# One square sum per tile, the first row maxima and query in halves, two weight sums on VectorE, and new orders of work in a two-layer gated cross-attention kernel

## The diff under test

The first row maximum and its transposed subtraction of tile 0 are in two halves (in both layers). The first query product of tile 0 goes to two banks and is copied in two halves, and the second half of the scores waits for the second. One square sum over 1024 columns of the gelu output takes the place of two over 512. Two of the four pieces of the second weight's absolute sum are made by VectorE. The front has nine fillers for eleven, two later fillers of two and one and one in layer 1 are gone, and the order of calls is new on every engine.

```diff
...
         self.layer, self.t, self.banks, self.x_in = layer, t, banks, x_in
         self.score_bank = (0, 1, 2, 3)
+        self.q_parts = C if layer == t == 0 else 1
+        self.q_before = before.q_parts if before else 0
+        self.parts = 2 if t in (0,) else 1
...
-        self.minus_maxT = sb(n + "minus_maxT", [H, P], BF16)
+        self.minus_maxT = [sb(n + f"minus_maxT{i}", [H // self.parts, P], BF16) for i in range(self.parts)]
...
+        def q_bank(a, o):
+            return banks[1][o][:, 0:P] if a.q_parts == C else a.banks[1][:, o * P:(o + 1) * P]
...
                 pe.wait_ge(a.s_xT, a.nth(1))
                 for o in range(C):
                     for k in range(C):
-                        mm = pe.matmul(a.banks[1][:, o * P:(o + 1) * P], wq[a.layer][:, k, o * P:(o + 1) * P],
+                        mm = pe.matmul(q_bank(a, o), wq[a.layer][:, k, o * P:(o + 1) * P],
                                        a.xT[:, k, :], start=(k == 0), stop=(k == C - 1))
-                mm.then_inc(a.s_q_psum, 1)
+                    if o >= C - a.q_parts:
+                        mm.then_inc(a.s_q_psum, 1)
...
-                pe.wait_ge(a.s_qT, a.nth(1))
+                pe.wait_ge(a.s_qT, a.q_before + 1)
                 if a.t == 0:
                     pe.wait_ge(s_k[a.layer], C)
                 if a.layer != a.t:
                     pe.wait_ge(s_v[a.layer], 2)
                 for o in range(C):
+                    if 0 < o < a.q_parts:
+                        pe.wait_ge(a.s_qT, o + 1)
                     for g in range(STRIPES):
                         rows = slice(g * STRIPE, (g + 1) * STRIPE)
                         pe.matmul(all_scores[a.t][:, g, o * SK:(o + 1) * SK], a.qT[rows, o, :],
...
                                   start=(o == 0), stop=(o == C - 1), skip_group_check=True,
                                   tile_position=(g * STRIPE, 0)).then_inc(a.s_scores, 1)
-            def max_turn(a):
-
-                pe.wait_ge(a.s_max, a.nth(1))
-                pe.matmul(a.banks[0][0:H, SW:SW + P], a.row_max[:, :], ident, start=False, stop=True,
+            def max_turn(a, i=0):
+                n = H // a.parts
+                pe.wait_ge(a.s_max, a.nth(i + 1, a.parts))
+                pe.matmul(a.banks[2 * i][0:n, SW:SW + P], a.row_max[:, i * n:(i + 1) * n], ident, start=False, stop=True,
                           skip_group_check=True).then_inc(a.s_maxT_psum, 1)
             def subtract_max(a, half):
+                i = half * (a.parts - 1)
+                n = H // a.parts
+                if half < a.parts:
+                    pe.wait_ge(a.s_maxT, a.nth(half + 1, a.parts))
                 if half == 0:
-                    pe.wait_ge(a.s_maxT, a.nth(1))
                     if a.layer == 0 and a.t == 0:
                         pe.wait_ge(s_head_ones, 1)
                 for g in range(2 * half, 2 * half + 2):
-                    mm = pe.matmul(all_scores[a.t][:, g, :], a.minus_maxT[:, :],
-                                   head_ones[:, g, :, :, :].rearrange("h o j k -> h (o j k)"),
+                    mm = pe.matmul(all_scores[a.t][:, g, :], a.minus_maxT[i][:, :],
+                                   head_ones[0:n, g - 2 * i, :, :, :].rearrange("h o j k -> h (o j k)"),
                                    start=False, stop=True, skip_group_check=True)
...
             pe.wait_ge(s_fixed, 1)
-            keep_warm(11, banks[1][1])
+            keep_warm(9, banks[1][1])
             query_turn(A0[0])
             keys(0, [banks[1][2 + o][:, 0:KEYS] for o in range(C)])
             query(A0[0])
             scores(A0[0])
+            query_turn(A0[1])
             values(0, banks[1][3])
-            query_turn(A0[1])
             gate_rows()
-            max_turn(A0[0])
+            max_turn(A0[0], 0)
+            max_turn(A0[0], 1)
+            subtract_max(A0[0], 0)
+            subtract_max(A0[0], 1)
             value_rows(0, 0, banks[1][2])
-            subtract_max(A0[0], 0)
             value_rows(0, 1, banks[1][3])
-            subtract_max(A0[0], 1)
             query(A0[1])
+            scores(A0[1])
             probs_turn(A0[0], 0)
             probs_turn(A0[0], 1)
             probs_turn(A0[0], 2)
-            scores(A0[1])
+            max_turn(A0[1])
             weigh_high(A0[0], 0)
-            pe.wait_ge(A0[0].s_probsT_low, 2)
-            keep_warm(2, banks[0][1])
+            subtract_max(A0[1], 0)
             weigh_high(A0[0], 1)
+            subtract_max(A0[1], 1)
+            weight_sum(0, banks[0][2][:, D:D + SUMS[0]])
             weigh_low(A0[0], 0)
             weigh_high(A0[0], 2)
             weigh_low(A0[0], 1)
             weigh_low(A0[0], 2)
-            weight_sum(0, banks[0][2][:, D:D + PIECES])
-            max_turn(A0[1])
-            heads_turn(A0[0])
-            subtract_max(A0[1], 0)
-            subtract_max(A0[1], 1)
-            keep_warm(1, banks[0][1])
-            attn_out(A0[0])
             probs_turn(A0[1], 0)
             probs_turn(A0[1], 1)
             probs_turn(A0[1], 2)
-            weight_sum(1, banks[0][3][:, D:D + PIECES])
-            keys(1, [banks[0][3][:, o * KEYS:(o + 1) * KEYS] for o in range(C)])
+            heads_turn(A0[0])
+            keep_warm(1, banks[0][1])
+            weight_sum(1, banks[0][3][:, D:D + SUMS[1]])
             weigh_high(A0[1], 0)
             weigh_high(A0[1], 1)
             weigh_low(A0[1], 0)
             weigh_high(A0[1], 2)
             weigh_low(A0[1], 1)
             weigh_low(A0[1], 2)
-            ff_turn(FF[0])
+            attn_out(A0[0])
             heads_turn(A0[1])
             query_means(banks[1][3][:, D:2 * D])
             attn_out(A0[1])
+            ff_turn(FF[0])
+            values(1, banks[1][3][:, 0:D])
+            hidden(FF[0], 0)
             over_turn(FF[0])
-            hidden(FF[0], 0)
             hidden(FF[0], 1)
+            ff_turn(FF[1])
             hidden_bias(FF[0])
-            ff_turn(FF[1])
-            values(1, banks[1][3][:, 0:D])
             over_turn(FF[1])
+            hidden(FF[1], 1)
             hidden(FF[1], 0)
-            hidden(FF[1], 1)
             hidden_bias(FF[1])
+            keys(1, [banks[0][3][:, o * KEYS:(o + 1) * KEYS] for o in range(C)])
             hidden_turn(FF[0], 0)
             hidden_turn(FF[0], 1)
             value_rows(1, 0, banks[0][3])
...
             def query(a):
-                act.wait_ge(a.s_q_psum, a.nth(1))
+                act.wait_ge(a.s_q_psum, a.q_before + 1)
                 copy(a.qT[:, :, :].rearrange("p c s -> p (c s)"), a.banks[1][:, 0:D]).then_inc(a.s_qT, 1)
-            def max_turned(a):
-
-                act.wait_ge(a.s_maxT_psum, a.nth(1))
-                copy(a.minus_maxT[:, :], a.banks[0][0:H, SW:SW + P], scale=-1.0).then_inc(a.s_maxT, 1)
+            def query_part(a, o):
+                act.wait_ge(a.s_q_psum, o + 1)
+                copy(a.qT[:, o, :], q_bank(a, o)).then_inc(a.s_qT, 1)
+            def max_turned(a, i=0):
+                act.wait_ge(a.s_maxT_psum, a.nth(i + 1, a.parts))
+                copy(a.minus_maxT[i][:, :], a.banks[2 * i][0:H // a.parts, SW:SW + P], scale=-1.0).then_inc(a.s_maxT, 1)
...
-            def square(f, half):
-                act.wait_ge(f.s_gel, half + 1)
-                at = slice(half * HALF, (half + 1) * HALF)
-                nc.scalar.activation(w12[:, 0, f.t * F + half * HALF:f.t * F + (half + 1) * HALF], f.hid[:, at], ACT.Square,
-                                     accum_out=f.sumsq[:, half:half + 1]).then_inc(f.s_gel, 1)
+            def square(f):
+                act.wait_ge(f.s_gel, 2)
+                nc.scalar.activation(w12[:, 0, f.t * F:(f.t + 1) * F], f.hid[:, :], ACT.Square,
+                                     accum_out=f.sumsq[:, :]).then_inc(f.s_gel, 1)
...
             turned(A0[0])
-            query(A0[0])
             picks(0)
             picks(1)
+            query_part(A0[0], 0)
+            query_part(A0[0], 1)
             picks(2)
+            turned(A0[1])
+            max_turned(A0[0], 0)
             value_high(0, banks[1][3])
+            max_turned(A0[0], 1)
             gate_tanh()
-            turned(A0[1])
-            max_turned(A0[0])
             soft(A0[0], 0)
             soft(A0[0], 1)
             weight_abs(0, 0)
-            probs_turned(A0[0], 0)
-            probs_turned(A0[0], 1)
             query(A0[1])
-            probs_turned(A0[0], 2)
             weight_abs(0, 1)
             weight_abs(0, 2)
             weight_abs(0, 3)
+            probs_turned(A0[0], 0)
+            probs_turned(A0[0], 1)
+            probs_turned(A0[0], 2)
+            max_turned(A0[1])
             weight_abs(1, 0)
-            weight_abs(1, 1)
-            max_turned(A0[1])
-            weight_abs(1, 2)
-            heads_turned(A0[0])
             soft(A0[1], 0)
             soft(A0[1], 1)
-            weight_abs(1, 3)
+            weight_abs(1, 1)
             probs_turned(A0[1], 0)
```

(215 more changed lines are left out.)

85 lines of the change are left out of this document (31 added, 54 removed).

## The program it belongs to

```python
x = x + tanh(g_xattn[0]) * attn0(layernorm(x), ctx)   # 16 heads of 16, softmax over 77 keys
x = x + tanh(g_ffn[0])   * bitffn(layernorm(x))       # 256 -> 1024 -> 256
x = x + tanh(g_xattn[1]) * attn1(layernorm(x), ctx)
x = x + tanh(g_ffn[1])   * experts(layernorm(x))      # the top one of 8 experts of 256 x 256

# bitffn: bitlinear, exact gelu, bitlinear
def act_quant(x):    scale = 127 / clip(max|x| of the row); return round(x * scale) / scale
def weight_quant(w): scale = 1 / clip(mean|w|);  return clip(round(w * scale), -1, 1) / scale
def bitlinear(x, w, b): return act_quant(rmsnorm(x)) @ weight_quant(w).T + b
```

## Baseline

| what | value |
|---|---|
| time, median of 3 (lowest to highest) | 73.55 us (73.37 to 74.74) |
| the profiled execution's own time | 73.5 us |
| span of its slowest core | 71.7 us (cores: 70.1 to 71.7) |
| TensorE (PE) busy | 63.3 us, 88% of the span |
| TensorE weight loads (PEld) busy | 41.2 us, 57% |
| VectorE (DVE) busy | 51.2 us, 71% |
| ScalarE (ACT) busy | 46.8 us, 65%; without a gap from 15 to 30 us |
| GpSimd (POOL) busy | 34.0 us, 47% |
| chain that ended last, by engine | PE 73%, DVE 11%, ACT 10%, issue 2% |

### Profiler output for the unedited kernel

The page is one execution under the profiler, slowest core; times in us unless marked ns, Lnnn a source line. Parts: engine busy times, 40 slices in busy tenths (PEclk is TensorE's granted clock), DMA queues, the critical chain, the costliest instruction groups (busy, mean ns, idle before and its releaser), DMA issues.

```text
span 71.7 us, 1528 instructions; the slowest of 8 cores (70.1 to 71.7 us)
## 1 busy us (share of the span) xinstructions
PE 63.3 (88%) x539; PEld 41.2 (57%) x539; DVE 51.2 (71%) x157; ACT 46.8 (65%) x114; POOL 34.0 (47%) x60
## 2 busy tenths in 40 slices
PE   4999799959898979999959999889898999999940
PEld 1437665846568855252838885456586665444820
DVE  0073676669838937769897949769559699999970
ACT  0702426999999999999993789997899264210000
POOL 1018000270198089944830589899994755400000
PEclk9999999999999999999965899999999999999999
DMA  0959999999999500000000000000000000000003
GB/s 0 182 194 302 305 302 320 338 292 305 349 407 361 197 9 5 0 0 0 0 0 0 5 0 0 9 0 0 0 0 0 9 0 0 0 0 0 0 20 131
DMA packets 2480, 7.24 MB, mean 101 GB/s; under 512 B 542, under 2 KB 1318, under 8 KB 1832
## 3 DMA queue, kind: packets, MB, share of 16 engines
q1 hardware_dynamic: 2324, 7.05, 31.7%
q10 hardware_dynamic: 148, 0.09, 0.4%
HBM read 6.88 MB, written 0.26 MB: 100 GB/s over the span
## 4 chain that ended last, share of the span: by engine, by line
PE 73%; DVE 11%; ACT 10%; issue 2%
PE bank L623 11%; PE bank L644 7%; PE bank L443 6%; PE bank L523 6%; PE bank L415 5%; PE bank L487 4%; DVE a0t_row_max L1099 4%; PE bank L637 4%; PE bank L581 4%; PE bank L457 4%; PE bank L566 3%; PE bank L475 3%; PE bank L556 3%; PE bank L573 2%; PE bank L492 2%; ACT a0t_probs L806 2%
## 5 line engine op out<-in xcount | busy, mean ns | idle before, releaser
L1546 POOL TENSOR_TENSOR ew_low<-ew,ew_high 128x512 f16<-128x512 f32 x8 | 9.1, 1158 | 0.2
L1105 DVE TENSOR_TENSOR a0t_probsT<-bank,a0t_probsT 128x512 f16<-128x512 f32 (+1 forms) x12 | 6.8, 597 | 2.3 <-ACT a0t_probsT L786 2.2
L1554 POOL TENSOR_SCALAR w_r<-w,w_inv 128x512 f32<-128x512 f32 x8 | 5.4, 692 | 6.0 <-DVE w_inv L1144 3.8
L644 PE MATMUL bank<-warm 128*64 128x512 bf16 x15 | 6.3, 571 | 0.9 <-DVE warm L1094 0.9
L1540 POOL TENSOR_SCALAR ew<-ew 128x512 f32<-128x512 f32 x8 | 5.2, 651 | 2.4 <-ACT ew_high L786 1.9
L1333 DVE SCALAR_TENSOR_TENSOR e_acc<-bank,e_mix_w,e_acc 128x256 f32<-128x256 f32 x14 | 6.2, 472 | 0.2
L786 ACT ACTIVATE a0t_probsT<-bank 128x512 f16<-128x512 f32 (+1 forms) x12 | 6.0, 524 | 0.4
L487 PE MATMUL bank<-first,a0t_probs 128*128 128x128 f32 x40 | 5.7, 278 | 0.2
L840 ACT ACTIVATE w_t<-w_r,minus_magic 128x512 bf16<-128x512 f32 x8 | 5.3, 716 | 0.0
L487 PEld LDWEIGHTS bank<-first,a0t_probs 128*128 128x128 f32 x40 | 4.4, 141 | 1.1 <-ACT a0t_probs L806 0.8
L832 ACT ACTIVATE w_r<-w 128x512 f32<-128x512 f32 x8 | 4.9, 634 | 0.0
(11 more groups left out here) (195 smaller groups left out, 164.6 us busy)
## 6 DMA issues: line engine op xcount, KB each, us to landing
w<-w SPq DMA_DIRECT2D x2, 1024.0 KB, 10.7
ew<-experts SPq DMA_DIRECT2D x2, 1024.0 KB, 16.0
layer_sb<-layer SPq DMA_DIRECT2D x1, 1024.0 KB, 14.9
first<-pack_a SPq DMA_DIRECT2D x1, 333.0 KB, 4.4
x_in<-x SPq DMA_DIRECT2D x2, 128.0 KB, 4.5
wq_sb<-wq SPq DMA_DIRECT2D x1, 256.0 KB, 5.2
wv_sb<-wv SPq DMA_DIRECT2D x1, 256.0 KB, 6.1
wo_sb<-wo SPq DMA_DIRECT2D x1, 256.0 KB, 6.3
```

Source lines behind the costliest of these rows:

```text
L644: pe.matmul(bank[0:64, :], warm[:, :], warm[:, :].unsqueeze(1).to_broadcast([P, HALF // 64, 64]), start=True, stop=True)
L1105: V.tensor_tensor(a.probsT[1][:, 4 * b:4 * b + n, :].rearrange("p c s -> p (c s)"), a.bank(b)[:, 0:n * P], a.probsT[0][:, 4 * b:4 * b + n, ...
L1546: G.tensor_tensor(ew_low[:, c, 2 * g:2 * g + 2, :].rearrange("p e n -> p (e n)"), ew[:, c, 2 * g:2 * g + 2, :].rearrange("p e n -> p (e n) ...
L1554: G.tensor_scalar(piece(w12_r, n, i), piece(w12, n, i), w_inv[:, n:n + 1], MAGIC, ALU.mult, ALU.add).then_inc(s_round[n], 1)
```

## Expected

TensorE was taken to pace the kernel (73% of the chain of waits, busy 88% of the span). Terms of 0.3 + 0.4 + 1.0 + 0.6 + 0.3 = 2.6 us, 2.3 kept, gave 71.2 us, range 69.5 to 73.5 us.

## Timing with the edit

New time over old: 0.9885, so faster.

| | before | after |
|---|---|---|
| time, median of 8 (lowest to highest) | 73.75 us (73.37 to 74.74) | 72.97 us (72.58 to 76.47) |
| ratio to before, 95% interval | | 0.9885 (0.9849 to 0.9921) |
| the profiled execution: time, span of the slowest core | 73.5, 71.7 us | 72.58, 70.8 us |
| PE / DVE / ACT busy on that core | 63.3 / 51.2 / 46.8 us | 63.3 / 52.9 / 45.7 us |

The change makes the kernel 1.15% faster, about 0.85 us.

The account below looks back on a forecast made before the run.

Parts of the forecast that it names:

- 0.6 us from 35 to 40 us, by a filled wait and a better clock: Between 35 and 40 us, TensorE idle 1.0 us at clock 0.66: layer 1 keys and an earlier last ternary piece save 0.6 us.
- Fewer fillers and an overlapped query at the front, 0.3 us: At the front, two of eleven fillers go and first query and scores overlap: 0.3 us counted of 1.3.
- A halved row maximum and early subtraction, 0.4 us: Halving the 1.45 us row maximum and subtracting straight after it starts the exponential about 0.4 us sooner.
- Tile 1's exponential 1.5 to 2 us sooner, of which 1.0 us net at the feed-forward: Tile 1's scores ahead of tile 0's transposes start its exponential 1.5 to 2 us sooner; 1.0 us net at the feed-forward.
- Layer 1, 0.3 us, by an expert copy out of the exponential's way: In layer 1, the 0.52 us expert copy leaves the way of the exponential; 0.3 us counted.
- The way to the other side, a late projection that leaves TensorE waiting and brings the clock down: Tile 0's projection, held about 2 us, delays the feed-forward; TensorE waits, clock falls: 75.2 us. Slower by over 2%: chance 0.08.

## Looking back

### Why the prediction was wrong

The prediction said 71.2 us (69.5 to 73.5) for 73.55, a gain of 2.35 us. Measured were 72.97 us and a ratio of 0.9885 (0.9849 to 0.9921), a gain of about 0.85 us. The direction was right and the time lies inside the range, but the gain forecast was almost three times too large.

**The main cause.** The change saves 1.5 to 2 us on a core at full clock (1.54 us from the first query product to the last addition of two such cores; over all executions the median span of such cores went from 70.9 and 71.2 us, in two sets of runs, to 69.2 us). About half of it is lost because more cores fall to half clock, and for longer, in the first feed-forward. Four of eight cores of the profiled execution fell to 1.2 GHz between 31.8 and 32.8 us, and the slowest of them, at half clock until 38.7 us, took 70.8 us where the cores at full clock took 68.9 to 69.4. What decides these falls is that the feed-forward's bias products have one row: made 32 rows wide in the changed kernel, which changes neither their length nor the order, 3 of 32 core spans lost clock (a mean clock below 0.985) instead of 43 of 64, and the time was 72.23 us, 0.9721 (0.9615 to 0.9828) of before. In the kernel before, the same widening took the spans that lost clock from 31 of 112 to 0 of 80.

Why the new order makes more cores fall is in part argued. It puts the one-row products of both tiles closer together (2.56 us from start to start for 3.6), with a full value product of 1.03 us no longer between them. With that product moved ahead of both pairs in the kernel before, 35 of 48 core spans lost clock and the time rose to 1.0312 (1.0162 to 1.0463). But a wait of 0.77 us took its place there and the pairs stayed 3.6 us apart. So less full work around the one-row products goes with more falls, and that closeness by itself does it is not shown.

By the ratios, lost clock costs about 0.35 us before the change (wide products alone made the kernel before 0.9952, 0.9926 to 0.9979) and about 1.2 us after it (0.9885 against 0.9721; the two intervals leave 0.4 to 2.0 us). The change with wide products in both kernels is 0.9721 / 0.9952, or 1.7 us; less 1.2 and plus 0.35 us, that is the 0.85 us measured. This splits the result and is no check of it, as the same ratios stand on both sides. By the medians of all executions the change with wide products is 1.26 us (73.49 to 72.23), so the share of the clock may be smaller.

**The step that failed: 0.6 us from 35 to 40 us, by a filled wait and a better clock.** The prediction read the granted clock of 0.66 there as the price of TensorE's idle 1.0 us, and took filling that idle time for the cure. In the kernel before with 32-row bias products the wait of 1.01 us is still there, on every profiled core, and none of them lost clock in the feed-forward. And after the change TensorE had hardly a gap from 27 to 32 us, and the clock fell all the same. In the profiled core before the change, too, one-row products, transposes and small value products came just ahead of the wait. The Trainium skill, "TensorE: Matmul & The Clock Gate", section "What's actually happening", says that a monitor sets the clock by how busy TensorE has been recently. This trace agrees only if busy isn't read off the profile's busy column: that stood at 4.82 of 5 us ahead of the fall. The part on the wait itself was also wrong, at full clock as well. The 1.01 us wait for the last ternary piece is gone, but a wait of 0.88 us for tile 0's rounded gelu output came in its place, and the key product of 1.12 us, which stood at 22.9 us before, is now done here. From the last gelu to tile 1's output the gain shrinks from 2.10 to 1.38 us: 0.7 us lost where 0.6 us were to be won.

**Reading one core.** The prediction summed along the slowest core before, the only one of eight at clock 0.976. It asked what a change does to that core and not how many cores will lose clock. In a maximum over eight cores that counts, and so does how long one of them stays there. Before, 18 of 21 executions had a core below 0.985, but none had one below 0.96. After, all eight had a core below 0.985, and seven had one at 0.954 or lower, which is twice as long at half clock.

**Fewer fillers and an overlapped query at the front, 0.3 us.** The size was near, 0.34 us, but the reason given was wrong. The prediction held the row maximum behind tile 1's statistics, which wait for x (7.91 us in the core that it read). In core 0 of the changed kernel x landed at 7.25 us, VectorE was free at 8.4 us and waited 0.58 us for the scores; in core 3, where x landed at 7.80 us, it still waited 0.49 us. At the very front the load of the query weights ended last: the first query product starts at 6.6 to 7.6 us with nine fillers and at 6.9 to 7.4 us with eleven, and cores at full clock have the same median span, 69.3 us, with either. So the fillers gave nothing, and the 0.34 us are the overlap of query copies and scores: 2.56 us from query product to row maximum before, 2.22 us with the overlap and a whole maximum.

**A halved row maximum and early subtraction, 0.4 us.** Mis-sized: 0.17 us from the first query product to the exponential, 4.76 us halved against 4.93 us whole. Two reductions take 1.51 us for 1.44, and TensorE's order still waits for the second maximum before it subtracts the first.

**Tile 1's exponential 1.5 to 2 us sooner, of which 1.0 us net at the feed-forward.** The exponential came 2.24 us sooner, 1.73 of them beyond the 0.51 us that tile 0's already had: right. The net term was rightly signed but not of one size: beyond the 0.51 us it was 0.5 us at the first gelu and 1.6 us at the last, because tile 0's projection came 1.9 us later, as foreseen, and tile 1's work did not.

**Layer 1, 0.3 us, by an expert copy out of the exponential's way.** 0.15 us, and nothing in the experts' products, as foreseen. At full clock the five terms came to 1.54 us (0.34, 0.17, 1.6, a loss of 0.7, and 0.15), of 2.6 us summed and 2.3 kept.

**The way to the other side, a late projection that leaves TensorE waiting and brings the clock down.** The clock did fall in the feed-forward, but with TensorE at work and not waiting, and in the profiled execution it cost 0.5 to 1.9 us of a core's time, which was not enough to turn the gain.

### What to carry to other kernels

On a kernel whose time is the maximum over eight cores, count the cores below full clock in every run before pricing anything. A change can save 1.5 us or more on each core at full clock and give half of that away in the one that loses its clock. Products of one row take TensorE's time, but here they didn't hold its clock up as 32-row ones did: widen them with zero rows (1.13 us for four passes either way), or keep full products between them. A wait that stands where the clock is low need not be what brought it down: here the wait stayed and the clock came back once the products ahead of it were wider. And time saved ahead of a load is saved only if the load isn't what ends last; fillers at the front that end just as the load lands look like part of the chain of waits, and taking them out gains nothing.

### What was unexpected of the hardware

- Four fp32 products of 512 columns take 1.13 us with one row and with 32 rows, but the clock fell in 43 of 64 core spans with the one and in 3 of 32 with the other. In the kernel before, 31 of 112 and 0 of 80, in one set of runs.
- Cores of one execution with the same program and the same work differ: in the profiled execution after the change, core 1 kept full clock and core 6 fell at 32.8 us.
- A wait of 1.01 us on TensorE left the clock at full speed on all eight profiled cores when the bias products ahead of it had 32 rows. With one row ahead of the same wait, one of eight profiled cores lost it.
- The kernel before with 32-row products is the steadiest of all, 73.29 to 73.67 us in ten executions. The changed kernel with them still spread from 71.44 to 74.26 us; one core of it ran at 0.95. In the changed kernel with tile 0's row maximum made whole again, a core whose load of keys came 1.5 us late was at half clock until 13 us, by the lengths of its products. Whether the shorter front makes that likelier stays open.
